# A routed block's first dispatch: rows kept in token order and fetched by index, slot table by one-hot products

## The diff under test

The normalised rows of the first routing are written group by group to a table in token order, by plain DMA. For each group VectorE makes one-hot rows of the slot's partition (`lanes`), GpSimd makes rows of the slot's column that carry the token number, and TensorE multiplies the two and adds up over all groups in one PSUM tile (`place`), so that it ends as a table of token numbers by slot; slots without a token get the number of a spare row. In the first expert stage GpSimd fetches an expert's rows from the table by index (`gather`, ten indirect DMAs an expert), SyncE writes them to the slot array (`store_rows`), and the loads then read the slot array as before. The first slot array is no longer filled with spare rows ahead; the filling of the second one moves from the start of the attention stage to the first routing. The masks and the centring of `Wv` move from the end of the first routing to the last step of the first expert stage. In the core of the diff below, lines that are only "..." leave lines out.

```diff
+                def write_rows(g):
+                    sp.wait_ge(xn_ready, g + 1)
+                    sp.wait_ge(row_ready, g + 1)
+                    sp.dma_start(table_grp[g], row[g % RING][:, :, :]).then_inc(tabled[g % RING], 16)
+
+                def keep_x(j):
+                    n = T // KEEPS
+                    sp.dma_start(S.acc[tag][j * n:(j + 1) * n, :], S.x[j * n:(j + 1) * n, :]).then_inc(S.kept, 16)
+
...
                     load(g)
-                    if XRING - PAIRS <= g:
-                        S.empty_rows(sp, tag, g - (XRING - PAIRS))
...
-                for dst, src in S.mix.loads:
-                    sp.dma_start(dst, src).then_inc(weights_loaded, 16)
...
+                sp.dma_start(S.table[T:, :].rearrange("(j p r) d -> p j (r d)", p=P, r=2),
+                             S.empty[:, :, :].rearrange("p (j r) d -> p j (r d)", r=2)).then_inc(spares_tabled, 16)
+                for g in range(NG):
+                    write_rows(g)
+                    if g + XRING < NG:
+                        load(g + XRING)
+                    if g == 2:
+                        for dst, src in S.mix.loads:
+                            sp.dma_start(dst, src).then_inc(weights_loaded, 16)
+                    if g < PAIRS:
+                        S.empty_rows(sp, "b", g)
+                    elif g < PAIRS + KEEPS:
+                        keep_x(g - PAIRS)
...
+                sp.wait_ge(spares_tabled, 16)
+                for u in range(RING):
+                    sp.wait_ge(tabled[u], NG // RING * 16)
+                sp.wait_ge(weights_loaded, 16 * len(S.mix.loads))
...
-                    c(dve.tensor_tensor(sidx[w][:, :, :], slot[:, :, :], over[:, :, :], ALU.add))
+                        dve.wait_ge(tabled[w], g // RING * 16)
+                    c(dve.tensor_tensor(sidx[:, :], slot[:, :, :].rearrange("p q k -> p (q k)"),
+                                        over[:, :, :].rearrange("p q k -> p (q k)"), ALU.add))
...
+                    c(dve.tensor_scalar(part_i[:, 0, :], sidx[:, :], P - 1, None, ALU.bitwise_and))
+                    c(dve.tensor_scalar(part_i[:, 1, :], sidx[:, :], 7, None, ALU.logical_shift_right))
                     c(dve.tensor_copy(row[w][:, :, FIRST], ef[u][:, :, 0]))
                     c.settle()
+                    if g >= 2:
+                        dve.wait_ge(tiles_ready, (g - 1) * GQ * TOPK)
+                    dve.tensor_copy(part_of[u][:, :, :], part_i[:, :, :]).then_inc(parts_ready, 1)
...
                     c.settle()
+
+                def lanes(g):
+                    u = g % 2
+                    dve.wait_ge(parts_ready, g + 1)
+                    if g >= 2:
+                        dve.wait_ge(placed, g - 1)
+                    dve.tensor_tensor(lane[u][:, :, :],
+                                      counting[:, 0:P].unsqueeze(1).to_broadcast([P, GQ * TOPK, P]),
+                                      part_of[u][:, 0, :].unsqueeze(2).to_broadcast([P, GQ * TOPK, P]),
+                                      ALU.is_equal).then_inc(lanes_ready, 1)
...
                     if s + 4 < NG:
...
+                        lanes(s)
...
+                c(dve.scalar_tensor_tensor(out=vacant[:, :], in0=pM[:, :], scalar=0.0, in1=spare_number,
+                                           op0=ALU.is_equal, op1=ALU.mult))
+                c.settle()
+                c(dve.scalar_tensor_tensor(out=S.index[:, :], in0=vacant[:, :], scalar=-1.0, in1=pM[:, :],
+                                           op0=ALU.add, op1=ALU.add))
+                c.settle()
 
             @block.tensor
...
+                            t = pe.matmul(pL[g % 2][:, q, :], xT[u][:, k, q * P:(q + 1) * P], S.rwT[:, k, :],
                                           start=(k == 0), stop=(k == DC - 1))
                     t.then_inc(logits_ready, 1)
+
+                def place(g):
+                    u = g % 2
+                    pe.wait_ge(lanes_ready, g + 1)
+                    pe.wait_ge(tiles_ready, (g + 1) * GQ * TOPK)
+                    for n in range(GQ * TOPK):
+                        t = pe.matmul(pM[:, :], lane[u][:, n, :], tile[u][:, n, :], start=(g == 0 and n == 0),
+                                      stop=(g == NG - 1 and n == GQ * TOPK - 1))
...
                         logits(s + 3)
+                    if 0 <= s - 1:
+                        place(s - 1)
...
-                    u = g % RING
-                    pool.wait_ge(xn_ready, g + 1)
-                    pool.wait_ge(row_ready, g + 1)
-                    S.apart(pool)
...
-                        for k in range(TOPK):
-                            pool.indirect_dma_start(
-                                S.slots[tag][:, :], bass.IndirectOffsetOnAxis(ap=sidx[u][:, q, k:k + 1], axis=0),
-                                row[u][:, q, :], None, bounds_check=E * CAP - 1,
-                                oob_is_err=False).then_inc(scattered[u], 16)
...
+                    u = g % 2
+                    pool.wait_ge(parts_ready, g + 1)
+                    if g >= 2:
+                        pool.wait_ge(placed, g - 1)
+                    for n in range(GQ * TOPK):
+                        at = g * GQ + n // TOPK
+                        pool.tensor_scalar(tile[u][:, n, :], counting, part_of[u][:, 1, n:n + 1],
+                                           token_number[:, at:at + 1], ALU.is_equal, ALU.mult).then_inc(tiles_ready, 1)
...
 
+                def store_rows(i, u, b):
+                    if TABLE:
+                        n = SIZES[b] // P
+                        ms = slice(b * FULL // P, b * FULL // P + n)
+                        sp.wait_ge(gathered[b], (i * 2 + u) * (n * 16) + n * 16)
+                        sp.dma_start(tail_d[i * 2 + u][:, ms, :], got[b][:, :, :]).then_inc(slotted[b], 16)
...
                         sp.wait_ge(xp_free, i * NU + ((u - 1) * UNITS + m + 1))
                     e = i * 2 + u
+                    if TABLE:
...
 
...
                 load(0, 0, 0, (0,))
-                load_tails(0, 0)
...
                     weights(0, 0, k)
+                for b in (1, 2):
+                    store_rows(0, 0, b)
...
+                load_tails(0, 0, 2)
 
                 def step(i, first, last):
                     for u in range(2):
                         if not (last and u == 1):
...
+                            for k in range(4 if TABLE else 2):
                                 weights(i1, u1, k)
...
                             load(i1, u1, 0)
...
+                            load_tails(i1, u1, 0)
+                            for b in (1, 2):
...
                             bias(i1, u1)
...
                                 weights(i1, u1, k)
...
                             load(i1, u1, 2)
+                            load_tails(i1, u1, 2)
 
                 loop_with_ends(sp, E // 2, step)
...
 
+                def gather(i, u, b):
+                    if due(i * 2 + u):
+                        pool.wait_ge(slotted[b], (i * 2 + u) * 16)
+                    if b == 0:
+                        pool.tensor_copy(where[u][:, :],
+                                         S.index[:, bass.ds((i * 2 + u) * SLABS, SLABS)]).then_inc(located, 1)
+                        pool.wait_ge(located, i * 2 + u + 1)
+                    S.apart(pool)
+                    for q in range(SIZES[b] // P):
+                        at = b * (FULL // P) + q
+                        pool.indirect_dma_start(
+                            got[b][:, q, :], None, S.table[:, :],
+                            bass.IndirectOffsetOnAxis(ap=where[u][:, at:at + 1], axis=0),
+                            bounds_check=T + CAP - 1).then_inc(gathered[b], 16)
+
                 def step(i, first, last):
...
                         if not (first and u == 0):
                             send(i if u else i - 1, 1 - u, UNITS - 1)
+                        if ahead:
+                            for b in range(BLOCKS):
+                                gather(i1, u1, b)
                         if tag == "a" and first and u == 0:
...
+                    s_i, t_i = S.mix.rc[:, 0, :], S.mix.rc[:, 1, :]
+                    c_.settle()
+                    c_(dve.tensor_scalar(bits[:, 0], s_i, l + 1, (N >> (l + 1)) - 1,
...
+                        if TABLE and last and c in MASKS:
+                            mask(MASKS.index(c))
+                        if TABLE and last and c == 26:
+                            diagonal()
+                        if TABLE and last and c == 30:
+                            centre_wv()
                         u, b, f = place(c)
                         if f == 1:
...
                     load(g)
-                for j in range(PAIRS):
-                    S.empty_rows(sp, "b", j)
                 for g in range(NG):
                     drained(sp, "O0", g)
```

(110 more changed lines are left out.)

49 lines of the change are left out of this document (21 added, 28 removed).

## What the kernel has to compute

```python
x = x + 0.5 * _L0_ffn_ref(_layernorm(x), router_w, router_b, w1, b1, w2, b2)
x = x + _L0_attn_ref(_layernorm(x), ...)
x = x + 0.5 * _L0_ffn_ref(_layernorm(x), router_w, router_b, w1, b1, w2, b2)

def _L0_ffn_ref(x, router_w, router_b, w1, b1, w2, b2):
    ...   # E = 16 experts, k = 2, capacity = 1280 slots each
    vals, idx = jax.lax.top_k(x2d @ router_w.T + router_b, k)
    gates = jax.nn.softmax(vals, axis=-1)
    flat_e = idx.reshape(-1)
    oh = (flat_e[:, None] == jnp.arange(E)[None, :]).astype(jnp.int32)
    pos = jnp.take_along_axis(jnp.cumsum(oh, axis=0) - 1, flat_e[:, None], axis=1)[:, 0]
    kept = pos < capacity
    slot_safe = jnp.where(kept, flat_e * capacity + pos, E * capacity)
    buf = jnp.zeros((E * capacity + 1, d), x.dtype).at[slot_safe].set(x_rep)
    packed = buf[:E * capacity].reshape(E, capacity, d)
    h = gelu(einsum('ecd,edf->ecf', packed, w1) + b1)
    expert_out = einsum('ecf,efd->ecd', h, w2) + b2
    ...   # each token adds up its two experts' rows, weighted by its gates
```

## The kernel as it stood

| what | measured |
|---|---|
| time, median of 3 runs | 2987.34 us (2984.68 to 2991.37) |
| profiled execution: its own time, its span | 2989.22 us, 2987.5 us |
| share of the span busy: TensorE, VectorE, ScalarE, GpSimd | 91%, 65%, 55%, 37% |
| TensorE busy from 400 to 800 us, in the first expert stage | 398.87 of 400 us |
| TensorE busy from 200 to 225 us and from 225 to 240 us | 0.00 us, 0.00 us |
| GpSimd busy in the same two stretches | 18.91 us, 3.89 us |
| DMA share and rate from 40 to 80 us | 1.06, 375 GB/s |
| DMA share and rate from 400 to 800 us | 0.50, 87 GB/s |

### Profiler output for the unedited kernel

How to read it: one execution, slowest core, us unless ns; L and a number is a source line. 1 busy time by engine, 2 the same in 40 slices (tenths; PEclk the granted TensorE clock), 3 DMA queues, 4 the chain that set the end, 5 groups by cost and what they waited for, 6 DMA issues and landing times. The chain is left out here.

```text
span 2987.5 us, 63574 instructions
## 1 busy us (share of the span) xinstructions
PE 2708.1 (91%) x21994; PEld 2158.7 (72%) x21994; DVE 1928.9 (65%) x4588; ACT 1651.5 (55%) x2813; POOL 1098.0 (37%) x1011
## 2 busy tenths in 40 slices
PE   6636999999999996899999999984999999999998
PEld 6635888888888884456666666653888888888886
DVE  5644666666666663578888888863666666666664
ACT  5524666566566553356565565542656656666663
POOL 2671323323323222444655656532332232222223
PEclk9999999999999997899999999996999999999999
DMA  9935454454454444600111111015445445445445
GB/s 339 315 123 121 82 93 83 83 93 78 86 94 78 87 59 112 221 16 27 50 51 40 55 36 54 32 53 113 84 85 93 78 86 94 78 87 96 76 75 157
DMA packets 541567, 281.23 MB, mean 94 GB/s; under 512 B 398487, under 2 KB 503707, under 8 KB 541056
## 3 DMA queue, kind: packets, MB, share of 16 engines
q1 hardware_dynamic: 479200, 202.41, 27.3%
q0 software_dynamic: 57888, 75.16, 14.8%
q10 hardware_dynamic: 4224, 0.52, 0.1%
HBM read 150.57 MB, written 146.41 MB: 99 GB/s over the span
## 5 line engine op out<-in xcount | busy, mean ns | idle before, releaser
L771 POOL DMA_INDIRECT acc_a<-ae_ob,ae_to x160 | 259.6, 1622 | 677.0 <-ACT ae_ob L720 568.8
L771 POOL DMA_INDIRECT acc_b<-be_ob,be_to x150 | 243.8, 1625 | 641.9 <-ACT be_ob L720 591.7
L738 ACT ACTIVATE be_h<-be_pH,b 128x512 f32<-128x512 f32 (+1 forms) x384 | 236.8, 617 | 354.4 <-PE be_pH L665 334.5
L738 ACT ACTIVATE ae_h<-ae_pH,b 128x512 f32<-128x512 f32 (+1 forms) x384 | 236.7, 616 | 345.3 <-PE ae_pH L665 329.6
L1479 POOL TENSOR_TENSOR m_xf<-m_tmp,m_xT 128x512 f32<-128x512 f32 x160 | 181.1, 1158 | 176.1 <-DVE m_tmp L1187 79.4
L1508 POOL DMA_INDIRECT slots_b<-m_row,m_sidx x128 | 141.4, 1104 | 204.0 <-issue 145.3
L1771 PEld LDWEIGHTS m_PP<-m_RP,m_KS 64*64 64x64 f32 x6656 | 115.9, 135 | 90.5 <-issue 89.4
L470 POOL DMA_INDIRECT slots_a<-ar_row,ar_sidx x128 | 126.0, 985 | 100.1 <-issue 73.2
L1771 PE MATMUL m_PP<-m_RP,m_KS 64*64 64x64 f32 x6656 | 130.4, 221 | 27.6 <-DVE m_A L1217 27.5
L665 PE MATMUL ae_pH<-ae_xT0h,ae_w_0h 128*128 128x512 f32 (+1 forms) x256 | 88.1, 344 | 73.1 <-DVE ae_xT0l L847 71.2
L1187 DVE SCALAR_TENSOR_TENSOR m_tmp<-m_B,m_ch,m_xx 128x512 f32<-128x512 f32 x160 | 114.0, 741 | 47.8 <-PE m_B L1881 31.4
(11 more groups left out here) (346 smaller groups left out, 8721.8 us busy)
## 6 DMA issues: line engine op xcount, KB each, us to landing
ae_stage<-in_w SPq DMA_DIRECT2D x64, 512.0 KB, 3.6
be_stage<-in_w SPq DMA_DIRECT2D x64, 512.0 KB, 3.6
slots_a<-empty SPq DMA_DIRECT2D x5, 4160.0 KB, 25.6
slots_b<-empty SPq DMA_DIRECT2D x5, 4160.0 KB, 31.3
ae_xq<-slots_a SPq DMA_DIRECT2D x252, 64.0 KB, 2.7
be_xq<-slots_b SPq DMA_DIRECT2D x252, 64.0 KB, 2.6
ar_xin<-in_x SPq DMA_DIRECT2D x16, 512.0 KB, 10.7
m_xin<-acc_a SPq DMA_DIRECT2D x16, 512.0 KB, 5.0
```

The costliest lines, as they stand in the source:

```text
L738: t = act.activation(dst[:, 0:SIZES[b]], pH[c % 2][:, 0:SIZES[b]], ACT.Gelu, bias=S.b1[:, bass.ds(i * (2 * FC) + (u * FC + f), 1)])
L771: pool.indirect_dma_start(S.acc[tag][:, :], bass.IndirectOffsetOnAxis(ap=to[m][:, q:q + 1], axis=0), ob[m][:, q, :], None, bounds_check=T ...
```

## Expected

The prediction took GpSimd's 128 scatters to set the first routing's end; -32 us there, +11 for the first expert's rows and +1 for the masks, written as -20 to -25 us, gave 2964 us, range 2945 to 2986 us.

## Timing with the edit

Change in run time: -0.54%.

The changed kernel takes 2974.46 us (median of 6 runs, 2967.8 to 2976.29) against 2986.79 us (6 runs) for the kernel before: a ratio of 0.9946, 95% interval 0.9933 to 0.9958. That is 12.3 us faster; the forecast was 2964 us, about 23 us faster.

| stretch (us in the traces) | before | after | difference |
|---|---|---|---|
| start to the first weight load of the first expert stage | 237.95 | 201.38 | -36.6 |
| that load to the first expert matmul | 13.0 | 23.2 | +10.2 |
| first expert matmul to the attention stage's first load of x | 923.4 | 933.3 | +9.9 |
| that load to the first weight load of the second expert stage | 870.7 | 874.9 | +4.2 |
| that load to the end | 942.4 | 939.6 | -2.8 |

The account below looks back on a forecast made before the run.

Parts of the forecast that it names:

- What bound the kernel: End of the first routing: GpSimd's 128 scatters, 1.28 us apart, set it; without them it ends 30 to 35 us earlier.
- The length of a step: First routing's groups: 16 more matmul instructions lengthen each step by about 2.1 us, 28 us over some 13 steps.
- What follows the last group: End of the first routing: one product and the index after the last group cost about 7 us.
- The first expert's rows: Start of the first expert stage: four indirect fetches, store, then load take 10 to 12 us before the first transpose.
- The loads an expert ahead: First expert stage: loads still come an expert ahead, and TensorE, busy for 398.87 of 400 us, bounds the stage.
- ten fetches an expert: First expert stage: the ten fetches for each expert fit into GpSimd's idle time.
- the masks in the last step: Last step of the first expert stage: the masks placed there may cost 1 to 2 us.
- the feared 2 to 3 us an expert: Chained fetch, store and load late in every expert; 15 experts lose 40 us, ending near 3005 us; slower given 0.10.
- The filling of the second slot array: Filling moved to the first routing: early waits for x may shrink; the attention stage it left gains little.
- -32 + 11 + 1: Sum in us of routing gain, first expert's rows and masks, written as -20 to -25 us.

## Review

### Why the prediction was right in its direction, and which terms were mis-sized

**What bound the kernel.** The prediction said that the issue of 128 scatters on GpSimd set the end of the first routing, not the groups' own work. This is the main cause of the gain. In the kernel before, the scatters stood 1.28 us apart, from 160 us on with the DMA engines' share at 0.28 and below; the last one started at 228.82 us, 46 us after VectorE's last row. With half of the scatters left out it started at 173.12 us, 7 us after that row, and the kernel took 57.6 us less (one run). The change has no scatters, and its routing ended with the index at 200.2 us. The next stage loaded its first weights at 201.38 us instead of 237.95 us: 36.6 us gained. The prediction had 30 to 35 us (its own end at 195 to 205 us, against 230 us, gives 25 to 35 us). It counted to the last scatter's issue and left out the 9 us from that scatter's start to the next stage's first load (the last scatter has to land before the barrier opens); behind the index the gap is 1.2 us.

The prediction's account of the scatters leaves out one part. GpSimd's first scatter started at 39.62 us, and 127 times 1.28 us after it is 202 us, not 228.82 us. The rest is three waits, 6.9, 9.3 and 10.2 us, for the spare rows that SyncE filled into the slot array ahead of the scatters. The change removed that filling with the scatters. By this sum, an estimate from these rows, the scatters without those waits would have ended near 202 us, about where the change's index stands. Such a kernel was not run, so how much of the gain needs the table and the one-hot products is open.

**The length of a step.** The prediction put 28 us on the groups: 16 more matmul instructions at 3.54 us, less 1.44 us of idle time, over 13 steps. This term was mis-sized. The last row came at 184.71 us, 2.2 us later than before, while ScalarE's wait of 12.8 us had gone and VectorE's waits for x had fallen from 17.5 to 9.7 us; undisturbed steps grew by 0.9 us, from 8.8 to 9.7 us, not by 2.1 us. The step of the prediction that failed is that TensorE's instructions set the growth and that VectorE's one-hot work fits beside them. With the filling of the second slot array put back to the attention stage, seven steps in a row took 9.67 to 9.69 us, whether the 16 logits instructions in them took 3.54 us or 1.96 us. VectorE waited for no other engine in that stretch, while TensorE waited three times, up to 3.2 us, for rows that come behind VectorE's work. So VectorE set the step; the largest of its new instructions took 1.23 us a step, and its waits for ScalarE, 0.5 to 1.0 us in an undisturbed step before, were nearly gone. TensorE had more room than counted also because its instructions ran faster in part of the steps: before, the same 16 logits took 3.5 to 3.6 us throughout.

**What follows the last group.** The prediction had 7 us, from no row, for the last product and the index after VectorE's last row; it took 15.5 us (184.71 to 200.2 us). Here the step that failed is one that was not taken: the one-hot rows that the change gives to GpSimd were never priced. They cost 0.98 us each, 7.8 us a group, which fits into a step of 9.7 us, but not into the last steps, which are 5 to 8 us long: the last 32 rows ran without a pause to 194.77 us. With 8 of these rows moved to VectorE, at 0.29 us each, the index came at 192.15 us and the kernel took 2965.14 us, 9.3 us less than the change, of which 7.8 us are traced to this. The two errors offset each other: the steps were put some 13 us too long (184.7 us against 182.5 - 12.8 + 28 = 197.7 us) and what follows 8.5 us too short. That the end at 200 us lay within the 195 to 205 us forecast is luck.

**The first expert's rows.** The chain of fetch, store and load that the first expert has to wait for was put at 10 to 12 us. From the first weight load to the first transpose it was 18.8 us against 8.9 us: 9.9 us, as forecast but for 0.1 us. SyncE issues the load of the stored rows 3.6 us after the store (209.72 to 213.28 us), waiting for its completion. The Trainium skill, in "DMA: Bandwidth & Descriptors" under "Two DMAs through the same engine are not ordered", asks for that wait: a DMA that reads what another wrote is issued after the first one's semaphore, even on the same queue. No run here leaves the wait out; the 3.6 us are its price here.

**The loads an expert ahead.** The prediction said that they still come an expert ahead, and that TensorE then bounds the stage. That holds for all experts but the first, and there it failed: it cost 9 to 10 us, about what is missing from the forecast (2974.46 us against 2964 us). While SyncE waits for the first expert's rows it can't issue the second expert's weights, which stand behind them in its order; it issued them 14.3 us after the first matmul instead of 6.1 us. ScalarE stood for 11.17 us at the cast of those weights, with the GELUs behind it in its program, and TensorE lost 8.71 us. With only these two loads issued earlier, TensorE had no such wait, the time fell to 2965.34 us, and the stretch from the first expert matmul to the next stage's first load was 923.1 us against 923.4 us before the change. So ten fetches an expert, the larger DMA share (0.6 to 0.7 instead of 0.5) and the masks in the last step cost less than 1 us together; the feared 2 to 3 us an expert did not come.

**The filling of the second slot array.** The prediction expected VectorE's early waits for x to shrink, and little from the attention stage. Both held, but the place has a price of its own: with the filling put back to the attention stage, the routing ended 7.7 us earlier, with waits for x of 3.7 instead of 9.7 us, and the kernel took 2960.43 us, 14.0 us less than the change. Of these the 7.7 us are traced to the place of the filling, and 7.2 us of the difference between the profiled executions lie in the attention stage, where they can't be put down to it (see below). So this part of the change took some 8 us from the gain, and nothing shows that it brought anything at the other end.

**The sum.** The forecast was -32 + 11 + 1, which is -20 us and not the "-20 to -25 us" written behind it; the likeliest time, 2964 us, stood 23 us below the kernel before. Traced: -36.6 us to the start of the experts, +10.2 us for the first rows, +9.9 us mostly for the late weights, and +1.4 us in the two later stages together, -15.1 us in the profiled executions and -12.3 us in the medians. What remains open is a part of the attention stage: it took 874.9 us after the change and 870.7 us before, and from 867.7 to 874.9 us in the four kernels of the experiments, with no order that follows from their edits. The two traces at 874.9 us show a granted clock of 0.77 in the stage's first 100 us, the other four (867.7 to 870.7 us) one of 0.81 to 0.82; what decides between them was not tried. Runs of one and the same kernel differ by as much: with the two weight loads issued earlier, one run took 2956.1 us at a mean granted clock of 0.965, the other three 2965.3 to 2966.6 us at 0.960 to 0.961. So a few us of a difference between two medians can be of this kind, and the stretch of the trace that an edit touches is the safer measure.

### What to carry to other kernels

When a slow engine that sets a stage's end is relieved, price the work that is put on it instead, and look at the last groups, where the steps are shorter than in the middle (5 to 8 us instead of 9.7 us here). Ask also which engine sets the step: here an instruction of 1.23 us on VectorE counted, and 16 more on TensorE did not. When a chain of transfers is put in front of other loads in the program of one issuing engine, ask what stands behind it: here the loss was not the chain's own 10 us alone but as much again, through loads for the next expert and ScalarE, which waited for them. A transfer moved to a stage where it is said to be free should be tried at both places.

### What the runs showed of the hardware that was not expected

The row of the granted clock reads full for the time before the trace's first clock record, whatever the clock was. Windows of the kernel before, then of the kernel after, 80 to 120 us:

```profile
80.00:120.00 40.00, 27.90 (x131) 27.47 (x131) 26.98 (x178) 23.46 (x39) 26.30 (x27) 1.00 0.94 290
```

```profile
80.00:120.00 40.00, 33.42 (x189) 32.46 (x189) 34.45 (x203) 23.86 (x41) 31.70 (x33) 0.73 0.89 306
```

By these rows TensorE ran at 1.00 before and at 0.73 after. Yet its 16 logits instructions took 3.54 us in each group before, and 3.54 us or 1.96 us after, near the ratio of the clock's two levels, 1.2 and 2.4 GHz: TensorE was at the lower level throughout the routing before, and at the higher one for part of the time after, when it had more to do. That the work brought the higher clock was not tried.

The traces show why the row misleads. Their first clock record, a rise to full, stands at 256.5 us in the kernel before (from there an expert matmul of 128x512 takes 0.39 us, ahead of it 0.63 us) and at 57.6 us in the kernel after, and the row has 1.00 for all the time ahead of it: in the kernel after it reads 1.00 from 39 to 44 us, where the logits at 39.91 us took 3.54 us. From the first record on, the row and the durations agree: it reads 0.50 from 89 to 93 us, where the logits at 89.29 us took 3.54 us, and 1.00 from 108 to 110 us, where those at 108.05 us took 1.96 us. So a mean granted clock of the whole kernel (0.981 before, 0.959 after) must not be read as a slower TensorE after the change. The Trainium skill, in "TensorE: Matmul & The Clock Gate" under "Seeing it yourself", warns that the recorded clock events can be unreliable and should be cross-checked; the durations of the same instructions are such a check, and here they contradict the row only ahead of the first record.

GpSimd needed 0.98 us for a row of 128x160 elements with one tensor input and two operations (31.32 us for 32), VectorE 0.29 us (1.17 us for four). The Trainium skill, in "GPSIMD Engine Reference" under "Engine selection", has one-input operations on GpSimd at roughly line rate; in this form, with the two scalars taken per partition, the runs show GpSimd 3.4 times slower than VectorE, and the measurement decides.
